# Second layer: expert weights as the stationary operand, residuals on VectorE, rows scattered with add into the output

**Trace summary.** The page is one execution under the profiler, slowest core; times in us unless marked ns, Lnnn a source line. Parts: engine busy times, 40 slices in busy tenths (PEclk is TensorE's granted clock), DMA queues, the critical chain, the costliest instruction groups (busy, mean ns, idle before and its releaser), DMA issues. The chain is left out here.

```text
span 1127.2 us, 13230 instructions
## 1 busy us (share of the span) xinstructions
PE 907.5 (81%) x5030; PEld 634.8 (56%) x5030; DVE 416.8 (37%) x988; ACT 304.6 (27%) x549; POOL 219.2 (19%) x191
## 2 busy tenths in 40 slices
PE   4589998878699999889975999981699992899950
PEld 3467777662543444336535888871477782566640
DVE  5825554230433554503991222220213354122211
ACT  2334544421113544422320111110244442111100
POOL 4575000100000000000234345431001134000023
PEclk9879988975666999955896999995699995999985
DMA  4920000000100000001275457317800001100002
GB/s 136 341 78 16 1 1 1 1 15 0 33 1 1 1 1 1 1 0 46 71 279 215 145 196 251 111 15 206 351 1 1 1 14 29 34 29 29 18 25 63
DMA packets 46259, 77.69 MB, mean 69 GB/s; under 512 B 9078, under 2 KB 38050, under 8 KB 43126
## 3 DMA queue, kind: packets, MB, share of 16 engines
q1 hardware_dynamic: 35126, 67.38, 16.8%
q0 software_dynamic: 9616, 8.44, 4.0%
q10 hardware_dynamic: 1456, 1.02, 0.3%
HBM read 58.16 MB, written 18.62 MB: 68 GB/s over the span
## 5 line engine op out<-in xcount | busy, mean ns | idle before, releaser
L1240 DVE TENSOR_REDUCE a_neg<-ps 111x2 f32<-111x666 f32 x72 | 61.4, 853 | 82.1 <-PE ps L1143 82.1
L1181 ACT ACTIVATE a_p<-ps 111x666 int32<-111x666 f32 x72 | 52.3, 727 | 84.9 <-PE ps L1155 84.9
L1143 PE MATMUL ps<-a_k,a_q 32*111 32x333 f32 x288 | 64.3, 525 | 11.1 <-DVE a_neg L1240 10.9
L1155 PE MATMUL ps<-a_q,a_k 32*111 32x333 f32 x288 | 65.6, 534 | 2.3 <-ACT a_p L1181 2.0
L2083 PE MATMUL ps<-l_we,x 97*128 (+1 forms) x144 | 53.4, 515 | 11.9 <-DVE x L2372 11.9
L1555 PE MATMUL ps<-ex_xa,ex_w 128*128 128x167 f32 x384 | 60.9, 317 | 2.1 <-DVE ex_hidden L1627 1.5
L1555 PEld LDWEIGHTS ps<-ex_xa,ex_w 128*128 128x128 f32 x384 | 58.0, 197 | 4.5 <-DVE ex_xb L1620 2.4
L1608 ACT ACTIVATE ex_silu<-ps 128x501 f32<-128x501 f32 x32 | 18.9, 590 | 147.9 <-PE ps L1563 147.9
L1074 PE MATMUL ps<-cen,a_wqk 96*128 96x333 f32 x96 | 46.4, 577 | 8.0 <-DVE cen L1217 8.0
L648 PE MATMUL ps<-x,txt_w 96*128 96x312 f32 x144 | 49.0, 501 | 0.7 <-ACT x L758 0.7
L2201 ACT ACTIVATE h<-ps 128x384 f32<-128x384 f32 x36 | 17.7, 492 | 116.6 <-PE ps L2083 116.6
(11 more groups left out here) (322 smaller groups left out, 1827.3 us busy)
## 6 DMA issues: line engine op xcount, KB each, us to landing
ex_w<-in_e_gu SPq DMA_DIRECT2D x16, 1152.0 KB, 10.8
l_we<-in_e_w SPq DMA_DIRECT2D x8, 1440.0 KB, 20.8
ex_w<-in_e_d SPq DMA_DIRECT2D x16, 576.0 KB, 8.2
slot_x<-txt_zeros SPq DMA_DIRECT2D x5, 1824.0 KB, 16.5
txt_w<-in_txt_w SPq DMA_DIRECT2D x4, 576.0 KB
y_rows<-y_rows SPq DMA_DIRECT2D x2, 999.0 KB
h<-slot_x SPq DMA_DIRECT2D x18, 96.0 KB, 1.9
slot_y<-sq SPq DMA_DIRECT2D x18, 96.0 KB, 1.6
```

The source lines that it names most:

```text
L1143: last = nc.tensor.matmul(ps[0:RT, FRONT + i, 0:SEQ], q[r, n % 4, t * RT:(t + 1) * RT], k[r, n % 4, :], start=True, stop=True)
L1155: last = nc.tensor.matmul(ps[0:RT, WEIGH + i, 0:SEQ], k[r, n % 4, t * RT:(t + 1) * RT], q[r, n % 4, :], start=True, stop=True)
L1181: nc.scalar.activation(p[:, n % 2, t, 2 * pair:2 * pair + 2, :], ps[0:RT, WEIGH:WEIGH + 2, 0:SEQ], ACT.Relu, bias=127.0 * MANT, scale=LOG2 ...
L1240: nc.vector.tensor_reduce(neg[:, n % 2, t, 2 * pair:2 * pair + 2, DH], ps[0:RT, FRONT:FRONT + 2, 0:SEQ], AX.X, ALU.max, negate=True).then_ ...
```

**Old kernel.**

| what | value |
|---|---|
| median of 3 runs | 1134.88 us (1121.53 to 1135.25) |
| profiled execution, its own time | 1129.06 us |
| its span | 1127.2 us |
| TensorE busy | 907.5 us (81%) |
| VectorE / ScalarE / GpSimd busy | 416.8 / 304.6 / 219.2 us |
| mean granted TensorE clock | 0.852 |
| 880 to 910 us (attention rounds): TensorE, VectorE, ScalarE busy of 30 us | 29.11, 11.66, 12.57; clock 1.00 |
| 940 to 970 us (rows scattered, first block): TensorE busy of 30 us | 13.59; clock 0.61 |
| 1000 to 1030 us (blocks): TensorE, VectorE, ScalarE busy of 30 us | 27.44, 7.60, 4.42; clock 1.00 |
| 1090 to 1128 us (tail): TensorE busy | 0 |

**Computes.**

```python
x = layernorm(h)                                   # h: (4, 333, 192)
# attention on distances, K = 12 heads of 16
scores = -(q2[..., None] - 2 * (xx[:, :, None, :] + muk[:, None, :, :]) + k2[:, None, None, :]) / E
xsel = softmax(scores) @ split_heads(x @ val_w + val_b)
a = x + xsel
h = h + layer_norm(gelu(a @ w1 + b1) @ w2 + b2 + a, ln_g, ln_b)
# 8 experts, the best one for each token
x = layernorm(h).reshape(-1, 192)
probs = softmax(x @ Wg)
gate, expert = max(probs), argmax(probs)
y = silu(x @ W1[expert] + b1[expert]) @ W2[expert] + b2[expert]     # 192 -> 768 -> 192
out = h + gate * y
```

**Patch.**

- TensorE no longer adds residuals: the two parts of the first layer's output are added on VectorE, as are h and the residual of the feed-forward part (with its bias prepared on GpSimd).
- The 192 features are contracted as 128 rows and a tail of 64 rows instead of twice 96. Two tails, of two output chunks, lie in partitions 0 to 63 and 64 to 127.
- In a block, W1 is the stationary operand, 128 columns at a time, and the transposed rows move, so the hidden units come out with features on partitions and the second transposition goes. The bias is ScalarE's, in six activations instead of two. W1 of a block's expert is read from DRAM for each block (593 KB, three blocks deep); only W2 stays in SBUF.
- Each row carries its gate and its token number. h is written to the output early; each block's gated rows are scattered by GpSimd with an indirect DMA that adds to the output. Each of these waits until the one before has landed. The store of block rows, the twelve gathers and the final sum go. The output has 128 more rows, which take the empty slots' rows.
- The products with mu become twelve more columns of the value product, transposed afterwards.

```diff
 XS_ROWS = (E1 - 1) * SLOTROWS + NSB * SLOTB
-EWS = C * FF + FC * D + D
+XE = XD + 4
+EW1 = FF + FF // 2 + FC
+EW2 = FC * D + D
...
                             .then_inc(s_we, 16)
+                    sp.wait_ge(s_on, 1)
+                    sp.dma_start(out[N:N + 128, :], v.zero[:, :]).then_inc(s_ba, 16)
+                    rows_out = out[0:N, :].rearrange("(t p) d -> p t d", p=RT)
+                    for b in range(B):
+                        sp.wait_ge(s_hn, b + 1)
+                        sp.dma_start(rows_out[:, ST * b:ST * (b + 1), :], v.ht[:, ST * b:ST * (b + 1), :])\
+                            .then_inc(s_ba, 16)
+
+                    def load_weights(u):
+                        if u >= WDEEP:
+                            sp.wait_ge(s_bs, 2 * (u - WDEEP + 1))
+                        own = sp.value_load(v.w1at[0:1, u:u + 1], min_val=0, max_val=(E1 - 1) * 128)
+                        sp.dma_start(v.bw[:, u % WDEEP, :], m.d["e1_w1"][bass.ds(own, 128), :])\
+                            .then_inc(s_bw[u % WDEEP], 16)
+
+                    def load_rows(u):
+                        if u >= XDEEP:
+                            sp.wait_ge(s_by, u - XDEEP + 1)
+                        rowat = sp.value_load(v.rowat[0:1, u:u + 1], min_val=0, max_val=XS_ROWS - SLOTB)
+                        sp.dma_start(v.bx[:, u % XDEEP, :], xs[bass.ds(rowat, SLOTB), :]).then_inc(s_br[u % XDEEP], 16)
 
...
+                            pool.wait_ge(s_tw, q + 1)
                             pool.wait_ge(s_sl, q + 1)
                             for t in range(ST * q, ST * (q + 1)):
                                 pool.indirect_dma_start(xs, bass.IndirectOffsetOnAxis(ap=v.slots[:, t:t + 1], axis=0),
                                                         v.xr[:, t, :], None).then_inc(s_pl, 16)
                     pool.wait_ge(s_pl, 16 * TILES)
+                    pool.wait_ge(s_ba, 16 * (B + 1))
+                    for u in range(NSB):
+                        pool.wait_ge(s_by, u + 1)
+                        if u:
+                            pool.wait_ge(s_bst[(u - 1) % 4], 16 * ((u - 1) // 4 + 1))
+                        pool.indirect_dma_start(out, bass.IndirectOffsetOnAxis(ap=v.to[:, u % XDEEP:u % XDEEP + 1], axis=0),
+                                                v.by[:, u % 4, :], None, compute_op=ALU.add).then_inc(s_bst[u % 4], 16)
                     for u in range(NSB - 4, NSB):
                         pool.wait_ge(s_bst[u % 4], 16 * (u // 4 + 1))
-                    pool.wait_ge(s_bk, 1)
-                    for t in range(TILES):
-                        pool.indirect_dma_start(v.xr[:, t, :], None, ys,
-                                                bass.IndirectOffsetOnAxis(ap=v.back[:, t:t + 1], axis=0))\
-                            .then_inc(s_gath[t // ST], 16)
...
                     def rows_in(i):
                         hold("rows", i, 2, (s_hc, 2 * i + 2))
-                        pe.wait_ge(s_yl[i], 64)
                         for t in range(ST):
                             b, at = spot(bank("rows", i), t)
-                            y = ps[0:RT, b, at:at + D]
-                            for k in range(2):
-                                nc.tensor.matmul(y, m.ident(RT), yr[:, k, ST * i + t, :], start=k == 0, stop=False,
-                                                 skip_group_check=True)
                             for c in range(C):
-                                last = nc.tensor.matmul(y[:, c * Q:(c + 1) * Q], m.h[0:Q, c, tile(i, t)], m.ident(Q),
-                                                        start=False, stop=c == C - 1, skip_group_check=True)
+                                last = nc.tensor.transpose(ps[0:RT, b, at + c * Q:at + (c + 1) * Q], m.h[0:Q, c, tile(i, t)],
+                                                           m.ident(Q))
                             if t:
                                 last.then_inc(s_h, 1)
...
-                    def up(j, units):
-                        for f in units:
-                            hold("up", (j, f), 1, (s_g, FC * j + f + 1))
-                            for c in range(C):
-                                last = nc.tensor.matmul(ps[:, bank("up", (j, f)), 0:SEQ], v.w1[:, c, f * 128:(f + 1) * 128],
-                                                        m.x[0:Q, c, seq(j)], start=c == 0, stop=c == C - 1)
-                            last.then_inc(s_u, 1)
+                    def up(j, f):
+
+                        for k in range(2):
+                            u = f + 3 * k
+                            hold("up", (j, u), 1, (s_g, FC * j + 2 * f + k + 1))
+                            nc.tensor.matmul(ps[:, bank("up", (j, u)), 0:SEQ], v.w1[:, u * 128:(u + 1) * 128],
+                                             v.xh[:, j % 2, 0, :], start=True, stop=False)
+                        for k in range(2):
+                            r = slice(64 * k, 64 * k + 64)
+                            nc.tensor.matmul(ps[:, bank("up", (j, f + 3 * k)), 0:SEQ], v.w1[r, FF + f * 128:FF + (f + 1) * 128],
+                                             v.xh[r, j % 2, 1, :], start=False, stop=True).then_inc(s_u, 1)
...
                     def down(j, t):
                         y = ps[0:RT, t // 2, t % 2 * 256:t % 2 * 256 + D]
                         if t == 0:
                             pe.wait_ge(s_g, FC * (j + 1))
                             if j:
-                                pe.wait_ge(s_n2, j)
-                        nc.tensor.matmul(y, m.x[0:Q + 1, 0, tile(j, t)], v.add[:, :], start=True, stop=False,
-                                         skip_group_check=True)
-                        nc.tensor.matmul(y[:, Q:D], m.x[0:Q, 1, tile(j, t)], m.ident(Q), start=False, stop=False,
-                                         skip_group_check=True)
+                                pe.wait_ge(s_ds, 2 * j)
                         for f in range(FC):
                             last = nc.tensor.matmul(y, v.hid[:, f, t * RT:(t + 1) * RT], v.w2[:, f, :],
-                                                    start=False, stop=f == FC - 1, skip_group_check=True)
+                                                    start=f == 0, stop=f == FC - 1, skip_group_check=True)
                         last.then_inc(s_w, 1)
...
-                    def first_products(i):
-                        hold("mu", i, 1, (s_e, i + 1))
+                    def values(i):
+                        hold("val", i, 2, (s_ve, i + 1))
                         pe.wait_ge(s_xf, 3 * i + 2)
-                        for c in range(C):
-                            last = nc.tensor.matmul(ps[0:HEADS, bank("mu", i), 0:SEQ], v.mu[:, c, :], m.x[0:Q, c, seq(i)],
-                                                    start=c == 0, stop=c == C - 1)
-                        last.then_inc(s_mu, 1)
-                        pe.wait_ge(s_xf, 3 * i + 3)
-                        for t in range(ST):
-                            hold("dist", (i, t), 1, (s_p, ST * i + t + 1))
-                            d = ps[0:RT, bank("dist", (i, t)), 0:SEQ]
-                            nc.tensor.matmul(d, m.x[0:Q + 1, 0, tile(i, t)], v.xk[:, :], start=True, stop=False)
-                            nc.tensor.matmul(d, m.x[0:Q, 1, tile(i, t)], m.x[0:Q, 1, seq(i)], start=False, stop=True)\
-                                .then_inc(s_d, 1)
-                        hold("val", i, 2, (s_ve, i + 1))
                         for t in range(ST):
                             b, at = spot(bank("val", i), t)
                             for c in range(C):
...
-                    BT, BU, BH, BD = 0, 1, 5, 7
-                    wat = {}
+                    BU, BD = 1, 5
 
                     def columns(u):
-                        pe.wait_ge(s_br[u % 4], 16 * (u // 4 + 1))
-                        if u:
-                            pe.wait_ge(s_bx, u)
-                        for c in range(C):
-                            last = nc.tensor.transpose(ps[0:Q, BT, c * SLOTB:(c + 1) * SLOTB],
-                                                       v.bx[:, u % 4, c * Q:(c + 1) * Q], m.ident(SLOTB))
-                        last.then_inc(s_bt, 1)
+                        pe.wait_ge(s_br[u % XDEEP], 16 * (u // XDEEP + 1))
+                        if u >= 2:
+                            pe.wait_ge(s_bx, u - 1)
+                        x, b = v.bx[:, u % XDEEP, :], 7 * (u % 2)
+                        nc.tensor.transpose(ps[:, b, 0:SLOTB], x[:, 0:128], m.ident(SLOTB))
+                        nc.tensor.transpose(ps[:, b, SLOTB:2 * SLOTB], x[:, 128:XD], m.ident(SLOTB)).then_inc(s_bt, 1)
 
                     def block_up(u):
-                        wat[u] = pe.value_load(v.wat[0:1, u:u + 1], min_val=0, max_val=(E1 - 1) * EWS)
                         pe.wait_ge(s_bx, u + 1)
-                        at = u % 2 * SLOTB
-                        for half in range(2):
```

(165 more changed lines are left out.)

277 lines of the change are left out of this document (134 added, 143 removed).

**Estimate beforehand.** The prediction took TensorE to bound the attention rounds and blocks, and GpSimd's gathers and DMA the end. Sum: 1135 - 24 (blocks) - 28 (tail) - 12 (attention) + 4 (first block's wait) = 1075 us, range 1050 to 1103.

**Effect.** Change in run time: -5.4%.

The kernel takes 1070.18 us (median of 4 runs, 1064.13 to 1072.39) where the kernel before takes 1131.18 us (median of its 4): the ratio is 0.946, with a 95% interval of 0.939 to 0.954. The forecast was 1075 us, 1050 to 1103. Medians here are over all runs of a kernel, while ratios leave out slow runs, and the trace with the sum of rows back on TensorE is of such a slow run, 1080.52 us.

What follows compares the result with a forecast made beforehand.

Steps and rivals of the forecast that it cites:

- Blocks: 18 expert blocks: TensorE would need about 5.0 to 5.6 us each; period from 7.03 to 5.7 us, 24 us off.
- The pace of the blocks: Blocks: scatter-adds wait for each other, about 1.6 us issue and 3.6 us to landing, beside weight loads; 5.7 us taken.
- Tail: After the last product: one scatter, about 5 us, and the finish, about 6, replace 39 us; 28 us off.
- Attention rounds: Four rounds: identity matmuls, residual matmuls and separate mu products leave TensorE; 3 us each counted, 12 us off.
- Reload: Before the first block: it waits longer for rows that share the queues with three weight loads; 4 us on.

**Why the forecast was right in total, and which of its steps were not.**

The kernel went from 1131 to 1070 us (ratio 0.946, 0.939 to 0.954); 1075 was forecast. The main cause is two removals, by stretches of the two traces that add up to the span's 59.0 us: the 18 expert blocks shrank by 32.9 us, from 130.1 to 97.2, because the time from one block to the next on TensorE fell from 7.03 to 5.24 us (by the traces' rows: no second transposition, 0.66 us; no wait for the copy of the transposed rows, 0.64; first products of 2.30 us instead of 2.85); and the tail behind the last product shrank by 26.9 us, from 39.2 to 12.3, because store, twelve gathers and a final sum gave way to one last scatter-add. The attention rounds gave 1.7 us, the reload between rounds and blocks cost 3.7, and the first layer, which keeps its work but for a wider zeroed buffer, took 1.2 less.

- **Blocks: forecast 24 us off, measured 32.9.** The list of TensorE's work was right: 5.0 to 5.6 us a block were worked out and 5.24 measured. Twelve passes of 128 columns cost 1.43 us, and the twelve with 64 rows only 0.87: they start in pairs, 6 or 7 ns apart, so the halves in partitions 0 to 63 and 64 to 127 run together. The Trainium skill says in "TensorE: Matmul & The Clock Gate", Part 3, that products with few rows run at the same time in separate row groups of the array; the trace agrees, 72 ns a pass instead of 119.
- **The pace of the blocks: a step that failed.** The forecast took the chain of scatter-adds, each waiting for the one before, as the slower one, 5.7 us. It added an issue of 1.6 us to a landing of 3.6, but the time to landing counts from the start of the issue: a scatter-add lands 3.5 us after its start once no weights stream, and with 0.75 us until the next one starts the chain could go every 4.3 us. With weight loads in flight the landing took 4.5 us on average, and the chain kept 5.25 us, level with TensorE. TensorE sets the pace: with the wait between scatters removed, the blocks took 96.6 us, as good as the 97.2 with it, and the time behind the last product fell from 12.3 to 9.2 us. The chain is close behind: with the 64-row products left out, products came 4.22 us apart and the last one 18.3 us earlier, but scatters, 4.8 us apart, gave 8.4 us of it back at the end; with both changes the second layer took 257.6 us instead of 279.1.
- **Tail: forecast 28 us off, measured 26.9.** With store, gathers and sum put back alone, the time behind the last product was 40.6 us again, the second layer took 26.2 us longer and the kernel 1093.7 us.
- **Attention rounds: forecast 12 us off, measured 1.7. This step failed too.** The forecast counted 3 us in each of four rounds, with no figure for what longer VectorE chains would take back. TensorE's busy time in the 156 us from 789 us on did fall from 131.9 to 119.5 us. But one of the four rounds could not give its whole share: the first sequence's sums ran from 775.0 to 780.4 us in the kernel before, and TensorE then waited for weights that landed at 790.3. And the work moved to VectorE and GpSimd, and it lies between one round's sums and the next round's products: GpSimd's residual (1.42 us), the sum of the first layer's parts (0.65 us), the adds out of PSUM. VectorE's busy time in that stretch rose from 52.9 to 65.4 us, and TensorE's waits between rounds from 3.2 to 10.0 us. With the residual and the later three of these sums left out, and TensorE's instructions as they were, the rounds fell by 7.0 us, to 146.6, where four other kernels with the changed rounds had 151.7 to 153.8; 3.4 us of it are shorter waits between rounds and 3.1 us the same instructions done in less time. TensorE's work still counts in part: with the sum of rows put back on it, 7.0 us of products within the rounds, they rose by 4.4 us in the one trace taken.
- **Its clock after the waits.** The windows from 850 to 910 us (TensorE busy, weight load, VectorE, ScalarE, GpSimd; then the granted clock), before

```profile
850.00:880.00 30.00, 29.11 (x159) 23.82 (x159) 10.71 (x39) 12.64 (x25) 4.17 (x3) 1.00 0.01 1
880.00:910.00 30.00, 29.11 (x164) 23.64 (x162) 11.66 (x46) 12.57 (x25) 4.18 (x3) 1.00 0.00 1
```

and after

```profile
850.00:880.00 30.00, 23.83 (x120) 17.65 (x118) 13.39 (x44) 10.55 (x21) 4.21 (x3) 0.96 0.03 9
880.00:910.00 30.00, 29.18 (x148) 22.03 (x148) 13.42 (x45) 10.47 (x23) 6.92 (x6) 0.90 0.03 9
```

  show part of the saved work turning into waiting, and the granted clock of a stretch falling from 1.00 (2.4 GHz throughout) to 0.96 and 0.90 (a mix with 1.2 GHz) behind those waits: the second window is as busy as before with 16 instructions fewer. How many microseconds the clock alone cost was not isolated.
- **Reload: forecast 4 us on, measured 3.7.** From the last counting product to the first transposition it was 12.3 us and is 16.0; the scattered rows landed in 5.31 us instead of 4.52 and the first block's rows in 4.53 instead of 1.98, beside three loads of weights. Which of them costs how much was not tried apart.

So the total came out near by luck, as two misses cancelled: 8.9 us too little for the blocks, 10.3 us too much for the attention rounds.

**What to carry to other kernels.**

Work taken from a full engine is worth its time only where that engine sets the pace; count what the move adds to the chain that the engine waits for, at the place where it waits. A time to landing counts from the start of the issue, so the issue is not added to it, and a chain of transfers that wait for each other may be as long as the compute beside it without showing in that engine's waits: it appears at the end as a lag. An indirect scatter with add, spread over the blocks, replaces a whole phase of store, gather and sum at the price of one landing, and of a lag of some 3 us here where each waits for the one before.

**What the runs showed of the hardware that was not expected.**

VectorE stood still beside GpSimd. Three norms of 111 x 192 float32 (SBUF to SBUF) take 0.96 us together, and 2.06 us when GpSimd's 1.41 us add starts 0.04 us before them, in the kernel after the change:

```profile
871.22 1.41 POOL L1882 TENSOR_TENSOR l_res<-l_hh,l_gb 111x576 f32<-111x576 f32 x1 [17.80 <-DVE l_hh L2346]
```

```profile
871.26 2.06 DVE L2241 TENSOR_SCALAR l_xr<-y_rows,l_mv,l_rs 111x192 f32<-111x192 f32 x3
```

The first of the three was held, 1481 ns instead of 376. With this add left out of the kernel none of these norms was (379 at most), while another norm beside another GpSimd add still took 1487. In the kernel before, the norms that ran beside a GpSimd add read PSUM, and none was held:

```profile
884.26 1.42 POOL L1863 TENSOR_TENSOR y_rows<-y_rows,l_gb 111x576 f32<-111x576 f32 x1 [25.72 <-DVE l_xn L2259]
884.30 1.25 DVE L2225 TENSOR_SCALAR l_n<-ps,l_mv,l_rs 111x192 f32<-111x192 f32 x3
```

The Trainium skill says in "SBUF — State Buffer", "SBUF: two separate sides", that GpSimd and VectorE's operations of some kinds share a pair of ports as an exclusive lock for a whole instruction; the trace agrees: the held norm ends 0.1 us after GpSimd's instruction does. So work moved to an idle GpSimd costs VectorE time too, here in a chain that limits the round. The change also exposed the norm of the two lines above: it reads SBUF after the change, and its three operations take 2.07 us beside the same add instead of 1.25.

A scatter-add of 128 rows lands 3.3 to 6.7 us after its start, 4.1 us in the median; in the kernel without the 64-row products the last ones, behind the weight loads, land after 3.5 to 3.6 us.
